# Products with unread results in the first four iterations of a decoder kernel's attention

### Which function is being tuned?

```python
# self-attention, per batch: 16 heads of 16, each split in two parts of 8
qkv = x @ w_qkv.T
q, k = apply_rope(q, cos, sin), apply_rope(k, cos, sin)
def sdpa(qh, kh):
    scores = einsum('bhqd,bhkd->bhqk', qh, kh) * scaler + add_mask
    return einsum('bhqk,bhkd->bhqd', softmax(scores), v)
out = sdpa(q1, k1) - lam * sdpa(q2, k2)
...                                  # group norm, times wo.T
x = layernorm(x + attn(x))
x = layernorm(x + cross_attn(x, ctx))    # 32 query heads of 8, 8 key heads
x = layernorm(x + experts(x))            # 8 routed experts (top 2), 2 shared
```

### What does the change do?

A helper issues k products of the 128x128 left half of the identity (float32, read as 16-bit numbers) with 240 columns of the same data. They go to the last 240 columns of PSUM bank 5, and nothing reads them. They are placed in PE's stream of iterations 0 to 3: 62 in iteration 0, 38 in iteration 1, 25 in iteration 2 and 9 in iteration 3. Nothing else changes.

```diff
--- before.py
+++ after.py
@@ -60,6 +60,7 @@
     (1, (("yT", 3, 0), ("cbk1", 5, 0), ("out", 3, 0), ("apv1", 2, 0), ("abk1", 2, 0), ("gm", 2, 0), ("cpv1", 4, 0))),
 )
 ITERATIONS = B + 7
+WARM = 240
 
 
 class Steps:
@@ -1028,22 +1029,35 @@
                 split_matmul(c_one[:, E:E + NE], lambda c: A.x2t_hi[:, c, :], lambda c: A.x2t_lo[:, c, :],
                              lambda c: wr_hi[:, c, :], lambda c: wr_lo[:, c, :], EC).then_inc(A.s_lgm, 1)
 
+            warm_in = id32[:].bitcast(F16)
+
+            def keep_warm(k):
+
+                for _ in range(k):
+                    pe.matmul(ps[:, 5, 512 - WARM:], warm_in[:, 0:P], warm_in[:, 0:WARM], start=True, stop=True)
+
             def body(n):
 
                 if live(n - 2):
                     exp_scores(A, n - 2, 0)
                 if live(n - 4):
                     max_scores(C, n - 4, 2)
+                if n in (2, 3):
+                    keep_warm(1)
                 if live(n - 2):
                     exp_scores(A, n - 2, 1)
                 if live(n - 4):
                     max_scores(C, n - 4, 3)
+                if n in (2, 3):
+                    keep_warm(2)
                 if live(n - 7):
                     route(n - 7)
                 if live(n - 2):
                     exp_scores(A, n - 2, 2)
                 if live(n - 4):
                     max_scores(C, n - 4, 4)
+                if n in (2, 3):
+                    keep_warm(2)
                 if live(n - 2):
                     exp_scores(A, n - 2, 3)
                 if live(n - 4):
@@ -1057,12 +1071,18 @@
                 if live(n - 4):
                     max_scores(C, n - 4, 6)
                     max_scores(C, n - 4, 7)
+                if n == 1:
+                    keep_warm(6)
+                elif n in (2, 3):
+                    keep_warm(2)
                 if live(n - 2):
                     exp_scores(A, n - 2, 5)
                 if live(n - 1):
                     stack_k(A, a_one, n - 1)
                 if live(n - 5):
                     back_T(C, n - 5, 1)
+                if n in (2, 3):
+                    keep_warm(2)
                 if live(n - 2):
                     exp_scores(A, n - 2, 6)
                     exp_scores(A, n - 2, 7)
@@ -1070,9 +1090,13 @@
                     restack(C, c_one, n - 4)
                 if live(n - 3):
                     out_project(n - 3)
+                if n == 1:
+                    keep_warm(8)
                 if live(n - 1):
                     max_scores(A, n - 1, 0)
                     max_scores(A, n - 1, 1)
+                if n == 1:
+                    keep_warm(4)
                 if live(n - 2):
                     values_self(n - 2, 0)
                     values_self(n - 2, 1)
@@ -1098,6 +1124,8 @@
                     x2_T(n - 6)
                 if live(n):
                     x_T(n)
+                if n == 0:
+                    keep_warm(26)
                 if live(n - 1):
                     max_scores(A, n - 1, 6)
                 if live(n - 4):
@@ -1113,12 +1141,18 @@
                     max_scores(A, n - 1, 7)
                 if live(n):
                     project_qk(n)
+                if n == 0:
+                    keep_warm(36)
                 if live(n - 3):
                     stack_q(C, c_one, n - 3)
                 if live(n - 2):
                     group_mean(n - 2)
+                if 1 <= n < 3:
+                    keep_warm(8)
                 if live(n - 1):
                     restack(A, a_one, n - 1)
+                if 1 <= n < 3:
+                    keep_warm(8)
                 if live(n - 4):
                     values_cross(n - 4, 1)
                 if live(n - 3):
```

### What did one profiled run look like?

How to read it: one execution, slowest core, us unless ns; L and a number is a source line. 1 busy time by engine, 2 the same in 40 slices (tenths; PEclk the granted TensorE clock), 3 DMA queues, 4 the chain that set the end, 5 groups by cost and what they waited for, 6 DMA issues and landing times. The chain is left out here.

```text
span 878.5 us, 19798 instructions
## 1 busy us (share of the span) xinstructions
PE 772.1 (88%) x7471; PEld 499.8 (57%) x7471; DVE 585.0 (67%) x1300; ACT 512.3 (58%) x941; POOL 312.7 (36%) x481
## 2 busy tenths in 40 slices
PE   2878888999999999998768989998999999999993
PEld 1335455555555555555434555566778778777662
DVE  2454677877787777776427988786656666565574
ACT  2344577787778777786423554554555555555443
POOL 3132344555555555555220276000222222222222
PEclk8577699999999999999659999999999999999998
DMA  8109000000000000000012578241232233222231
GB/s 239 61 22 275 1 2 2 2 1 2 2 2 3 1 2 2 1 3 1 1 31 92 163 229 265 101 138 37 45 49 47 46 49 50 43 45 48 48 110 60
DMA packets 38282, 50.99 MB, mean 58 GB/s; under 512 B 9265, under 2 KB 33073, under 8 KB 38193
## 3 DMA queue, kind: packets, MB, share of 16 engines
q1 hardware_dynamic: 31040, 40.39, 15.5%
q0 software_dynamic: 7152, 9.34, 6.5%
HBM read 31.04 MB, written 18.68 MB: 57 GB/s over the span
## 5 line engine op out<-in xcount | busy, mean ns | idle before, releaser
L1326 POOL DMA_INDIRECT acc<-y_sb,xin x39 | 60.5, 1552 | 223.1 <-ACT y_sb L1394 223.1
L1650 PE MATMUL ps<-wr,xr_hi 128*128 x624 | 129.3, 299 | 0.0
L675 DVE TENSOR_REDUCE c_qs<-ps 128x4 f16<-128x512 f32 x128 | 83.4, 692 | 37.3 <-PE ps L933 35.7
L1650 PE MATMUL ps<-xg_hi,wsh 128*128 128x512 f16 x320 | 103.4, 385 | 4.3 <-DVE xg_lo L1512 4.3
L675 DVE TENSOR_REDUCE a_qs<-ps 128x4 f16<-128x512 f32 x128 | 85.2, 690 | 24.2 <-PE ps L933 23.1
L508 ACT ACTIVATE a_pt<-ps 128x512 f32<-128x512 f32 x128 | 74.7, 595 | 41.9 <-PE ps L950 39.6
L1365 ACT ACTIVATE th<-ps 128x384 f32<-128x384 f32 (+1 forms) x118 | 57.2, 485 | 71.1 <-PE ps L1650 70.9
L1650 PE MATMUL ps<-wr,xr_lo 128*128 x312 | 93.4, 299 | 0.0
L1370 ACT ACTIVATE hs<-th 128x384 f16<-128x384 f32 x78 | 36.6, 470 | 78.2 <-DVE th L1522 78.2
L508 ACT ACTIVATE c_pt<-ps 128x512 f32<-128x512 f32 x128 | 69.8, 604 | 19.8 <-PE ps L950 19.5
L1519 DVE SCALAR_TENSOR_TENSOR th<-th,ps 128x384 f32<-128x384 f32 (+1 forms) x118 | 65.0, 550 | 22.8 <-ACT th L1365 22.5
(11 more groups left out here) (209 smaller groups left out, 1759.6 us busy)
## 6 DMA issues: line engine op xcount, KB each, us to landing
wst<-in_wx SPq DMA_DIRECT2D x30, 640.0 KB, 4.4
xs<-zero SPq DMA_DIRECT2D x1, 5031.0 KB, 23.2
xin<-xs SPq DMA_DIRECT2D x39, 129.0 KB, 2.1
acc<-x_row SPq DMA_DIRECT2D x4, 512.0 KB, 3.3
x_row<-acc SPq DMA_DIRECT2D x8, 256.0 KB, 5.6
out<-x_row SPq DMA_DIRECT2D x8, 256.0 KB, 2.1
x_row<-in_x SPq DMA_DIRECT2D x1, 1536.0 KB, 10.7
wst<-in_wqkvT SPq DMA_DIRECT2D x1, 768.0 KB, 4.6
```

The costliest lines, as they stand in the source:

```text
L675: dve.tensor_reduce(t.qs[:].rearrange("p (c i) s -> p c i s", i=NI)[:, c:c + 4, f % 4, USED], score_bank(t, "m", b, f).rearrange("p (j n) ...
L1326: pool.indirect_dma_start(acc, bass.IndirectOffsetOnAxis(ap=row, axis=0), y_sb[:, n % 2, :], None, compute_op=ALU.add).then_inc(f_acc, 16)
L1650: ins = pe.matmul(o, l[x], r[y], start=(first and n == 0), stop=(last and n == m - 1), skip_group_check=not (first and last))
```

### How long did it take before?

| | |
|---|---|
| time, median of 3 runs | 883.74 us (883.25 to 884.34) |
| profiled execution: its own time, and its span | 880.8 us, 878.5 us |
| PE busy | 772.1 us, 88% of the span |
| PEld busy | 499.8 us, 57% |
| DVE busy | 585.0 us, 67% |
| ACT busy | 512.3 us, 58% |
| POOL busy | 312.7 us, 36% |
| mean granted TensorE clock | 0.935 of full speed |

### What did the forecast say?

The prediction took PE's order, often at half clock, to set the pace in the first 110 us. Gains of 13.5 us less 1.5 us of products on the path took 883.7 to 871.7 us, range 867.5 to 877.0.

### What happened to the run time?

The kernel now needs 0.76% less time.

The changed kernel takes 876.5 us (median of 8 runs, 871.24 to 881.25) against 883.04 us for the kernel before in the same rounds (8 runs, 880.37 to 884.54). The ratio is 0.9924, 95% interval 0.9898 to 0.995: 0.8% faster, 6.5 us. The forecast was 871.7 us.

A forecast was written before the change was run, and what follows sets the result against it.

The forecast's parts named there:

- PE sets the pace at half clock, and the others at full: First 110 us: PE's order sets the pace, often at about half clock; at full clock the other engines end last.
- 3 us in the first stretch: 20 to 35 us: full clock wins 3 us, since DVE's 6.8 us of maxima and copies stay on the path.
- 5 us in the second stretch: 35 to 50 us: PE's 13.2 us would need 6.6, but ACT's 8.1 us set the end; 5 us won.
- so I expect the full clock in iterations 0 to 3: Iterations 0 to 3: each clock fall follows pauses of PE, which the products fill, so the clock stays full.
- 5.5 us in the third stretch: 65 to 80 us: PE's 15.0 us would need 8.4, ACT's 6.8 with handshakes somewhat more; 5.5 us won.
- 1.5 us of products on the path: 72 products after iteration 0, or 7 us, lie mostly in pauses; 1.5 us of them lengthen the path.
- Nothing from the slow stretch in iteration 4: Slow stretch after the 3.94 us pause before 92.64 us: iteration 4 gets no products, so it stays and gives nothing.

### Why was the prediction right in its mechanism and the sum too large?

The main cause of the measured gain is PE's clock in the first 30 us. (The start of an iteration is here the first product of its exponential scores.) In the kernel before PE's work runs at 1.2 GHz from its first projection (512 columns in 0.43 us at 10 us) until about 30 us, while few stages are live and PE pauses often. With the products it is at 2.4 GHz from before 10.3 us on (0.21 us), and iteration 2 starts at 29.75 us in place of 33.81. With the products of iterations 0 and 1 alone the kernel took 876.8 us, ratio 0.9932 (0.991 to 0.9954), as much as the whole change gives (0.9924, 0.9898 to 0.995). Of the 6.0 us that it won over the kernel before, 4.5 are there when iteration 2 starts in its profiled execution, and 1.2 more come in iteration 2, where the clock fell at about 35 us and not right at the iteration's start. With all products in place but 8 columns wide it took 885.6 us, ratio 1.0027: it is the work that PE does which counts, not the instructions.

The forecast was 871.7 us, 867.5 to 877.0. That the first 8 runs of the changed kernel came inside, at 876.5 us, is partly luck: 10 later runs had a median of 880.9 us (ratio 0.9947, 0.9909 to 0.9985), and all 18 have 878.2. The direction and its reason hold in both sets; the size doesn't.

- **That PE sets the pace at half clock, and the others at full: right.** The 32 products of an iteration's values took 3.64 us at the one and 1.93 at the other, but an iteration that got its clock back became only 5 of 27 us shorter.
- **3 us in the first stretch (20 to 35 us): too small.** It is 4.1 us in both profiled executions of the changed kernel. The forecast counted nothing before 20 us, where the granted clock reads 1.00 up to 17 us, so it missed that the first projection too ran at half clock: 2.6 us against 1.3. Products in iteration 0 alone gave 1.9 us at the start of iteration 2, those of iterations 1 to 3 alone 2.4.
- **5 us in the second stretch (35 to 50 us): the size was right, the condition failed.** The step was "so I expect the full clock in iterations 0 to 3". In both profiled executions the clock was lost at about 33 and 35 us, at the end of a pause of 1.03 us in the one and 2.3 us behind it in the other. In that pause PE waits for an exponential, and the two products ahead of it did not fill it. Iteration 2 took 27.97 and 26.03 us, against 26.78 before. With ten more products in that pause the clock stayed up in the one execution profiled, and iteration 2 took 22.11 us: 4.7 us less than before. That kernel took 874.2 us, ratio 0.9904 (0.987 to 0.9938).
- **5.5 us in the third stretch (65 to 80 us): the size was right, but it comes only in some executions.** In the one of 871.68 us the clock was back by 57 us and iteration 3 took 22.12 us, 5.2 less than before; in the one of 880.09 us it fell at about 59 us and iteration 3 took 27.49 us, 0.1 more. With the ten more products in iteration 2 it fell in iteration 3 as well, 27.49 us. Where the forecast had a sure gain, there is one that comes and goes.
- **1.5 us of products on the path: the size is near, and it is paid where the clock is lost.** A product of 240 columns takes 0.2 us there. In the execution of 871.68 us three pairs among the scores of iteration 2 took 0.37 to 0.40 us each on a PE without a pause, 1.1 us together. The sixteen at the iteration's end cost about 0.8 us more, since PE ran them at half clock from 53 us on; in the execution of 880.09 us, at full clock, they cost nothing. Iteration 2 without its 25 products took 25.57 us, against 26.03 with them where the clock fell about as late, and 27.97 where it fell sooner.
- **Nothing from the slow stretch in iteration 4, which gets no products: right.** PE's wait for VectorE there is 3.91 us against 3.94, and the clock after it is at half as before.

Forecast: 3 + 5 + 5.5 - 1.5 = 12 us. Measured by the starts of iterations 2, 3 and 4 in the execution of 871.68 us: 4.1 - 1.2 + 5.2 = 8.1 us; in that of 880.09 us: 4.1 + 0.75 - 0.1 = 4.7 us, of which 0.7 us were left at the end of the span. The median gain is 6.5 us in the first set of runs. So 871.7 us was forecast where 876.5 came: the step that was too sure is the full clock in iterations 2 and 3.

What stays open is part of the spread. From the start of iteration 4 to the end no product was added, yet that part of the span took 789.6 us in the execution of 871.68 us, 794.5 in that of 880.09 us, and 790.6 in the kernel before. Of the 5 us between the two, 1.1 us have come up by the x transposes of iteration 4, where the half clock lasted longer in the second; 1.4 more by the start of the experts, and the rest inside them. Why the clock falls at one moment in one execution and at another in the next stays open.

### What carries over to other kernels?

Where a pipeline fills and PE pauses, look at the distance between the starts of equal products, not at busy time: half the pace meant half the clock here, and work with unread results, in pauses that another engine ends, won it back at no cost that showed in iterations 0 and 1. Place it first where the clock has never been up, since that gain came in all four profiled executions with these products; a fill that was too thin saved 0.75 us in one execution, lost 1.2 in another, and did no better than no fill. Forecast what each recovered stretch is worth from the engine that ends last there, and give the recovery itself a chance below one.

### What was not expected of the hardware?

- The view by stretch gave a granted clock of 1.00 up to the first change it shows, though 512 columns took 0.43 us. With 8-column products it said so until 56 us, and the mean clock of that kernel's profiled execution, 0.947, is above that of the kernel before (0.935) at a longer time. The kernel before itself shows means from 0.928 to 0.952, at times that don't follow them (882.86 us at 0.928, 882.59 at 0.951). The mean granted clock is not a measure to compare such kernels by.
- The same program loses and regains its clock at other moments from one execution to the next. The 26 products at the start, which begin at half clock, took 5.34 us in one execution of the changed kernel, 4.77 in the other, and 4.11 with iteration 0's products alone. The Trainium skill, "TensorE: Matmul & The Clock Gate", Part 1, calls the moment of the rise run-variable; these numbers agree.
- A stretch at half clock outlasts the pauses ahead of it. In the kernel before PE had no pause from 63.4 us on, its values at 74 us still took 3.64 us, and only at about 78 us did its products come at full pace again.
- The spread widened: 10 runs of the changed kernel lay between 870.6 and 883.97 us, 22 runs of the kernel before beside them between 879.15 and 886.75. The 18 runs of the changed kernel fall into two groups, 8 from 870.6 to 875.9 us and 10 from 878.1 to 884.0, with nothing between. Whether iteration 3 keeps its clock makes 5.2 us, which is near the distance of the groups; that it is what parts them is not shown, with one profiled execution in each. With the products of iterations 2 and 3 left out, 7 runs lay within 4.1 us (874.43 to 878.55).
